# Sorted experts of a vision transformer: twelve 128-row tiles become nine units of two 64-row tiles

### What does this kernel compute?

```python
def _moe(x, Wg, bg, W1, b1, W2, b2):            # 592 tokens x 192, E = 8, FF = 768
    gates = jax.nn.softmax(xt @ Wg + bg, axis=-1)
    top1 = jnp.argmax(gates, axis=-1)
    for e in range(E):
        h = jax.nn.gelu(xt @ W1[e] + b1[e], approximate=False)
        y = h @ W2[e] + b2[e]
        out = jnp.where((top1 == e)[:, None], y, out)

h = tok(x)                                      # patch embedding
h = h + attn_and_moe(layernorm(h), ...)         # the sorted experts
h = h + ffn(layernorm(h), ...)                  # 8 dense experts, top 2 weighted
h = h + attention(layernorm(h), ...)
h = h + soft_slots(layernorm(h), ...)           # 64 slots, each with its own 192x768 and 768x192 weights
```

### Which lines change?

The tile has 64 rows, of which there are at most 17; two tiles make a unit of 128 rows, with a weight set each. The products of the two are issued in turn, each with 64 stationary columns, into the two halves of the output's partitions. Eight weight places replace two, three in each of the slot weights' first places and two beside them, so the first slot group's loads go behind the gather, into the dense loop. The first weights are kept as 128 and 65 rows (64 and the bias) in place of 96 and 97, the second ones with six consecutive rows per partition. All sorted rows are loaded ahead of the units, and the loops are written out. Four small loads bring the layer norm's columns in the 128+64 split.

```diff
-RT = 128
+RT = 64
 NRT = (NTOK + NE * (RT - 1)) // RT
+UNITS = (NRT + 1) // 2
+UR = 2 * RT
+RING = 8
+KA, KB = 128, D - 128
...
-        w2d = w["L0_attn_W2"].rearrange("e (m p) d -> e p m d", m=FT)
+        w2d = w["L0_attn_W2"].rearrange("e (p m) d -> e p m d", m=FT)
...
+            for i, n in enumerate(("ln2_g", "ln2_b")):
+                v = w[f"L0_attn_{n}"].unsqueeze(1)
+                load(sp, lnx[:, i, 0:1], v[0:KA], "ld_small")
+                load(sp, lnx[0:KB, i, 1:2], v[KA:D], "ld_small")
...
-            for q in range(QP):
-                fc1_load(sp, 0, q, 0)
-            fc2_load(sp, 0, 0)
...
+            for i in range(3):
+                subtile_load(i)
+            sp.wait_ge(sem("scattered"), 16 * TT)
+            rows_of = xsorted.rearrange("(k p) d -> p k d", p=UR)
+            load(sp, xs[:, 0:2], rows_of[:, 0:2], "ld_xs_first")
+            for i in range(3, 5):
+                subtile_load(i)
+            load(sp, xs[:, 2:], rows_of[:, 2:], "ld_xs_rest")
+            for i in range(5, RING):
+                subtile_load(i)
+            for p in range(UNITS):
+                nxt = [i for i in (2 * p + RING, 2 * p + RING + 1) if i < NRT]
+                ex = [expert_of(sp, i) for i in nxt]
+                if nxt:
+                    sp.wait_ge(sem("up_mm"), 2 * p + 2)
+                    for i, e in zip(nxt, ex):
+                        w1_load(sp, i, e)
+                    sp.wait_ge(sem("moe_y_mm"), p + 1)
+                    for i, e in zip(nxt, ex):
+                        w2_load(sp, i, e)
+                sp.wait_ge(sem("y_out"), p + 1)
+                load(sp, ysorted[p * UR:p * UR + UR], ys[:, p], "st_sorted")
...
+            for q in range(2):
                 fc1_load(sp, 0, q, 0)
...
+            for e in range(NE - 2):
+                sp.wait_ge(sem("ffn_z"), e * 4 + 4)
+                down_load(sp, e % 2, e + 2)
+                sp.wait_ge(sem("ffn_y_mm"), e * TT + TT)
+                up_load(sp, e % 2, e + 2)
+                if e < 2:
+                    fc1_load(sp, 0, e + 2, 0)
+                else:
+                    fc2_load(sp, 0, 0, (e - 2) * GS // 4, (e - 1) * GS // 4)
...
+            def up(p):
+
+                pe.wait_ge(sem("xk"), p + 1)
+                pe.wait_ge(sem(f"ld_w1_{p % (RING // 2)}"), (48 if 2 * p + 1 == NRT else 96) + 96 * (2 * p // RING))
+                for n in range(2):
+                    for k in range(2):
+                        rows = (KA, KB + 1)[k]
+                        for u in range(min(2, NRT - 2 * p)):
+                            ins = mm(ps[RT * u:RT * u + RT, n, 0:384], xk[0:rows, p % 2, k, RT * u:RT * u + RT],
+                                     w1r[(2 * p + u) % RING][0:rows, k, 384 * n:384 * n + 384], k == 0, k == 1)
+                    ins.then_inc(sem("up_mm"), 1)
...
+            for p in range(UNITS):
+                h_transposes(p)
+                if p + 2 < UNITS:
+                    x_transposes(p + 2)
+                if p + 1 < UNITS:
+                    up(p + 1)
+                down(p)
             keep_clock(1, 19)
```

More of the change, by code:

```diff
@@ L52 @@
 for _name, _n in (("ident", 128), ("sel", 128), ("kmask", HH), ("vmask", IPT), ("eye", S), ("cos", HD),
-                  ("sin", HD), ("bmask", TT * B), ("rev", NE), ("pmask", 2), ("mhalf", 8), ("valid", 1), ("level", LEVELS),
-                  ("lower", NE * NE), ("tile", NRT), ("before", TR), ("ones", TR)):
+                  ("sin", HD), ("bmask", TT * B), ("rev", NE), ("pmask", 2), ("mhalf", 8), ("valid", 1),
+                  ("lower", NE * NE), ("before", TR), ("ones", TR), ("level", LEVELS), ("tile", NRT)):
     CONSTS[_name] = (_at, _at + _n)
@@ L131, in carve @@
             return (wa, wb)[which][0:parts, lo:lo + n]
-        w1r = carve(0, KH + 1, 2 * 2 * FF).rearrange("p (u k f) -> p u k f", u=2, k=2)
-        w2r = carve(0, 128, 2 * FT * D).rearrange("p (u m d) -> p u m d", u=2, m=FT)
+        WSET = 2 * FF + FT * D
+        spare = carve(0, 128, 2 * WSET)
+        wset = [fc1[:, 0, WSET * i:WSET * i + WSET] for i in range(3)]
+        wset += [fc2[:, 0, WSET * i:WSET * i + WSET] for i in range(3)]
+        wset += [spare[:, WSET * i:WSET * i + WSET] for i in range(RING - 6)]
+        w1r = [s[:, 0:2 * FF].rearrange("p (k f) -> p k f", k=2) for s in wset]
+        w2r = [s[:, 2 * FF:].rearrange("p (m d) -> p m d", m=FT) for s in wset]
         wproj = carve(0, 128, KT * D).rearrange("p (k d) -> p k d", k=KT)
@@ L153, in vit_tower @@
         ohT = carve(1, 128, NPAD)
[L156 to L163, removed]
+        xs = carve(1, UR, UNITS * D).rearrange("p (u d) -> p u d", u=UNITS)
+        xk = carve(1, 128, 2 * 2 * UR).rearrange("p (v k n) -> p v k n", v=2, k=2)
+        hs = carve(1, UR, FF)
+        hk = carve(1, 128, FT * UR).rearrange("p (m n) -> p m n", m=FT)
+        ys = carve(1, UR, UNITS * D).rearrange("p (u d) -> p u d", u=UNITS)
+        zeros = carve(1, UR, D)
+        krot, ktmp, kq = (carve(0, TR, TT * HD).rearrange("p (t d) -> p t d", t=TT) for _ in range(3))
+        order = carve(1, TR, NCONST - NKEEP)
         before, ones = order[:, 0:TR], order[:, TR:2 * TR]
+        level, tile_number = order[:, 2 * TR:2 * TR + LEVELS], order[0:1, 2 * TR + LEVELS:]
         count = carve(1, TR, NE * LEVELS).rearrange("p (e l) -> p e l", e=NE)
@@ L172, in vit_tower @@
         row_sum = carve(1, TR, TT)
-        zT = (hT[:, 0:ZT, :], hs.rearrange("p u f -> p (u f)")[:, 0:ZT * NPAD].rearrange("p (m n) -> p m n", m=ZT))
+        zT = (hT[:, 0:ZT, :], xs.rearrange("p u d -> p (u d)")[:, 0:ZT * NPAD].rearrange("p (m n) -> p m n", m=ZT))
         rT = hT[0:KH, ZT, :]
@@ L192, in vit_tower @@
         lnv = sb("lnv", [KH, 4, 2])
+        lnx = sb("lnx", [128, 2, 2])
         nw = sb("nw", [TR, D])
@@ L203, in vit_tower @@
         tile_expert = sb("tile_expert", [1, NRT], I32)
-        xsorted = nc.dram_tensor("xsorted", (NRT * RT, D), F32).ap()
-        ysorted = nc.dram_tensor("ysorted", (NRT * RT, D), F32).ap()
+        xsorted = nc.dram_tensor("xsorted", (UNITS * UR, D), F32).ap()
+        ysorted = nc.dram_tensor("ysorted", (UNITS * UR, D), F32).ap()
         fb1 = sb("fb1", [128, 2, FF])
@@ L275, in rowb @@
             return v.unsqueeze(0).broadcast_to([n, v.shape[0]])
-        w1d = w["L0_attn_W1"].rearrange("e (k p) f -> e p k f", k=2)
-        w2d = w["L0_attn_W2"].rearrange("e (m p) d -> e p m d", m=FT)
+        w2d = w["L0_attn_W2"].rearrange("e (p m) d -> e p m d", m=FT)
         downd = w["L0_ffn_down_w"].rearrange("e (c p) f -> e p c f", c=3)
@@ L286, in vit_tower, with w1_load, w2_load @@
         fb2d = w["L1_ffn_fc2_bias"].rearrange("(g s) f -> g s f", s=GS)
[L289 to L297, removed]
+        N_ATT0, N_SMALL = 6, 28
+        def w1_load(sp, i, e):
+            s = i % RING
+            wide = w["L0_attn_W1"][bass.ds(e, 1)].rearrange("o k f -> k (o f)")
+            load(sp, w1r[s][:, 0], wide[0:KA], f"ld_w1_{s // 2}")
+            load(sp, w1r[s][0:KB, 1], wide[KA:D], f"ld_w1_{s // 2}")
+            load(sp, w1r[s][KB:KB + 1, 1], w["L0_attn_b1"][bass.ds(e, 1)], f"ld_w1_{s // 2}")
+        def w2_load(sp, i, e):
+            s = i % RING
+            load(sp, w2r[s], w2d[bass.ds(e, 1)].rearrange("o p m d -> p (o m) d"), f"ld_w2_{s // 2}")
         def expert_of(sp, tile):
@@ L314, in fc1_third, with fc2_load @@
             load(sp, fc1v[:, u, q0:q1, c, :], fc1t[g, c][:, q0:q1, :], f"ld_fc1_{u}")
[L316 to L320, removed]
+        def fc2_load(sp, u, g, lo=0, hi=GS):
+            for i in range(lo, hi):
+                par, slot = i // QP, i % QP * 2 + i // QP
+                load(sp, fc2[:, u, slot * FT * D:(slot + 1) * FT * D], fc2d[g, slot], f"ld_fc2_{u}_{par}")
         def bias1_load(sp, u, g):
@@ L406, in _ @@
             load(sp, order, consts[0:TR, NKEEP:], "ld_order")
-            for u in range(2):
-                load(sp, xsorted[u * NRT // 2 * RT:(u + 1) * NRT // 2 * RT].rearrange("(k p) d -> p k d", p=RT),
-                     zeros.rearrange("p (k d) -> p k d", d=D), f"st_sorted_{u}")
+            load(sp, xsorted.rearrange("(k p) d -> p k d", p=UR), bcast(zeros, 1, UNITS), "xsorted_zero")
             for u in range(2):
@@ L415, in _ @@
                 bias2_load(sp, u, u)
-            for q in range(QP):
-                fc1_load(sp, 0, q, 0)
-            fc2_load(sp, 0, 0)
[L421 to L453, removed]
+            sp.wait_ge(sem("tile_expert"), 1)
@@ new lines, in subtile_load @@
+            def subtile_load(i):
+                e = expert_of(sp, i)
+                w1_load(sp, i, e)
[8 more added lines that the diff above has]
+            load(sp, xs[:, 2:], rows_of[:, 2:], "ld_xs_rest")
@@ new lines, in _ @@
+            for tt in range(TT):
+                sp.wait_ge(sem(f"moe_back{tt}"), 16)
+            for q in range(2):
+                fc1_load(sp, 0, q, 0)
+            for e in range(NE - 2):
[7 more added lines that the diff above has]
```

(96 more changed lines are left out.)

### Where does the old version spend its time?

One profiled execution on the slowest core, in us unless ns is written; L12 is line 12 of the kernel. 1 busy time (PEld: TensorE's weight loads), 2 busy tenths in 40 slices (PEclk: granted clock), 3 DMA queues, 4 the chain that ended last, 5 costly groups with the idle time before them and its releaser, 6 DMA issues.

```text
span 490.5 us, 7926 instructions
## 1 busy us (share of the span) xinstructions
PE 381.1 (78%) x2878; PEld 270.0 (55%) x2878; DVE 153.3 (31%) x421; ACT 121.7 (25%) x268; POOL 88.3 (18%) x168
## 2 busy tenths in 40 slices
PE   1964357999999947999956989587999968585765
PEld 1643354577777535878744666354665535262533
DVE  1259741011111243334284574773011001010001
ACT  2220200445432015222201456223122202020110
POOL 2033114000000610000013680404031301030000
PEclk9987558799999968899985999959999989798979
DMA  8247995678894101131236000632999999999992
GB/s 219 44 83 206 401 377 137 175 220 238 241 241 123 38 9 33 50 94 50 64 121 266 0 2 2 226 160 74 408 410 418 411 417 415 413 418 409 415 408 61
DMA packets 45816, 104.23 MB, mean 212 GB/s; under 512 B 8486, under 2 KB 29206, under 8 KB 42210
## 3 DMA queue, kind: packets, MB, share of 16 engines
q1 hardware_dynamic: 44258, 103.00, 59.3%
q0 software_dynamic: 1536, 0.93, 0.9%
HBM read 100.63 MB, written 3.27 MB: 212 GB/s over the span
## 4 chain that ended last, share of the span: by engine, by line
PE 43%; SPq 21%; DVE 11%; DMA 10%; POOL 5%; issue 5%; ACT 3%; POOLq 0%; ACTq 0%; DVEq 0%
PE ps L517 37%; SPq L271 20%; DMA fc<-in_L_ffn_fc_weight 4%; DMA fc<-xsorted 3%; POOL rs L1493 2%; DMA fc<-in_x 2%; POOL xsorted L1541 1%; POOL t L1547 1%; PE ps L531 1%; PE ps L724 1%; SPq L300 1%; DMA xsorted<-t,place 1%; DMA t<-ysorted,place 1%; DVE a L1026 1%; PE ps L705 1%
## 5 line engine op out<-in xcount | busy, mean ns | idle before, releaser
L517 PE MATMUL ps<-fc 128*111 128x192 f32 (+5 forms) x544 | 118.1, 384 | 4.6 <-DVE shared L1194 2.9
L517 PEld LDWEIGHTS ps<-fc 128*111 128x111 f32 (+5 forms) x544 | 86.2, 183 | 30.5 <-issue 7.6
L517 PE MATMUL ps<-fc,shared 128*32 128x192 f32 (+3 forms) x1280 | 78.9, 391 | 28.6 <-DMA fc<-in_L_ffn_fc_weight 23.1
L517 PEld LDWEIGHTS ps<-fc,shared 128*32 128x32 f32 (+2 forms) x1280 | 42.3, 117 | 61.9 <-issue 43.8
L531 PE MATMUL ps<-cst,t 111*96 111x111 f32 x48 | 10.3, 396 | 31.0 <-DVE t L957 27.0
L1473 ACT ACTIVATE shared<-ps 128x384 f32<-128x384 f32 x16 | 7.0, 488 | 108.5 <-PE ps L517 108.5
L1292 DVE COPY shared<-ps 128x333 f32<-128x333 f32 x8 | 4.0, 506 | 90.3 <-PE ps L882 90.3
L1152 DVE SCALAR_TENSOR_TENSOR a<-ps,shared,a 111x192 f32<-111x192 f32 x48 | 20.0, 417 | 33.6 <-PE ps L517 33.4
L1492 POOL TENSOR_SCALAR ve<-mv 111x3 f32<-111x3 f32 x14 | 2.8, 199 | 142.9 <-DVE mv L945 142.1
L517 PE MATMUL ps<-xT,fc 64*128 64x296 f32 x192 | 26.9, 428 | 0.0
L1582 POOL TENSOR_TENSOR shared<-shared,cst 111x128 f32<-111x128 f32 x48 | 17.6, 402 | 48.1 <-PE ps L882 48.1
(11 more groups left out here) (217 smaller groups left out, 474.2 us busy)
## 6 DMA issues: line engine op xcount, KB each, us to landing
fc<-in_L_ffn_fc_weight SPq DMA_DIRECT2D x64, 576.0 KB, 18.8
fc<-in_L_ffn_fc_weight SPq DMA_DIRECT2D x28, 1152.0 KB, 17.7
fc<-in_L_attn_W SPq DMA_DIRECT2D x24, 576.0 KB, 4.9
fc<-in_L_ffn_down_w SPq DMA_DIRECT2D x16, 192.0 KB, 3.2
fc<-in_L_ffn_fc_weight SPq DMA_DIRECT2D x2, 1536.0 KB, 8.0
fc<-in_x SPq DMA_DIRECT2D x4, 432.0 KB, 8.8
fc<-in_L_ffn_up_w SPq DMA_DIRECT2D x8, 192.0 KB, 2.4
fc<-in_L_ffn_fc_weight SPq DMA_DIRECT2D x2, 768.0 KB, 11.9
```

The costliest lines, as they stand in the source:

```text
L517: return pe.matmul(o, l, r, start=start, stop=stop, **k)
```

### How fast was the old version?

| | |
|---|---|
| median of three runs | 493.18 us (490.4 to 494.79) |
| profiled execution, its time | 492.37 us |
| profiled execution, its span | 490.5 us |
| TensorE busy | 381.1 us (78% of the span) |
| VectorE, ScalarE, GpSimd busy | 153.3, 121.7, 88.3 us |
| bytes moved | 104.23 MB, 212 GB/s over the span |
| chain that ended last | TensorE 43%, SyncE's queue 21%, VectorE 11%, transfers 10% |

### Did it help?

Run time went up by 1.9%.

The changed kernel takes 503.06 us (median of four runs), against 493.37 us before: a ratio of 1.0194, with a 95% interval from 1.0131 to 1.0257. It is slower, by 1.3 to 2.6%, where 481.5 us were forecast. Runs of one kernel spread over 5 to 12 us here, with granted clocks that differ, so the stages are read from the traces and the medians serve for the whole.

A forecast was written before the change was run, and what follows sets the result against it. TensorE's products were taken to pace the sorted experts' loop, with weights barely ahead. From 493.2 us, minus 15 (loop), plus 2 (small loads), plus 1.5 (stalls) gave about 481.5 us, range 474 to 489 us.

The forecast's parts named there:

- Two 64-column tiles side by side cost what one 128-row tile does: Sorted experts' products on TensorE: two 64-column tiles stream side by side, so a unit costs about 5.5 us.
- Nine units make the loop about 56 us, 15 us saved: Sorted experts' loop: nine units replace twelve tiles, about 50 us plus 3 to 5 us unhidden links; 15 us saved.
- 20 MB come near 406 GB/s from 71 us on: Sorted experts' weight loads: 17 sets take about 52 us, barely ahead of the products; 1 to 2 us of stalls.
- The turn that the forecast started from: Sorted experts' loop before the change: a turn of two tiles, 11.1 us, TensorE busy 11.03 us of it.
- The rival that was named: Sorted experts' weights still at 240 GB/s: 84 us, loop ends near 159 us, kernel 496 us; slower by over 1%: 0.06.
- The four small column loads cost 2 us: Four more small loads go ahead of the wait that ScalarE leaves at 34.99 us, with little slack: plus 2 us.
- The slot weights fit into the dense loop: First slot group's weight loads, moved into the dense loop, whose queues are mostly empty: no cost in the sum.
- All behind shifts: Stages behind the sorted experts move with them, the slot stage bound by its loads as before; no term of its own.

### Why was the prediction wrong?

**Main cause: the smaller tiles bought nothing, because their weights, and the rows queued among them, come too late, and the edits that make room for them cost time elsewhere.** The sorted experts took 71.7 us before and 68.5 after, and counted from the scatter of their rows 88.3 and 89.6 us. With the first eight weight sets fetched ahead of the routing (with fixed experts, so that those tiles compute with the wrong one) the loop took 59.2 us, and the kernel 487.0 us, 4.3 less than before the change, where the change as it stands takes 9.7 more. With the slot loads behind the dense loop and the column loads off the shared semaphore as well, the loop took 56.5 us and the kernel 483.4 us, 8.0 less than before.

Point by point:

- *Two 64-column tiles side by side cost what one 128-row tile does, 5.5 us a unit.* Right: 5.91 us. The 40 records of a unit's two products took 4.76 us, where 40 records of two whole-width tiles took 9.24 before. "TensorEngine Tiling (Array Packing)" of the Trainium skill, section Key Properties, says that different tiles can load weights and multiply in parallel; the trace agrees (4.76 against 9.24 us).
- *Nine units make the loop about 56 us, 15 us saved.* Right only where the weights are there: 56.5 us were measured with the first eight sets ahead and the two other edits, 68.5 us as the change stands. The first product began 7.8 us later, 3.5 of them from the small loads and 3.1 from the scatter, whose rows could be loaded 16.2 us after its start (13.1 before); that the weight loads in the queues held it up is argued, not shown. Two waits inside the loop came on top, 3.20 us for rows and 2.39 us for first weights. Behind each the clock granted to TensorE was 0.50 (105.2 to 110 and 142 to 146 us), its 1.2 GHz level, instead of 1.00: 2.1 and 3.4 us more for the same 40 records.
- *20 MB come near 406 GB/s from 71 us on, so 1 to 2 us of stalls.* This is the step that failed: the supply was mis-sized. With the queues full the loop's stretch moved 279 to 322 GB/s, and the loop took 12 us more than the 56.5 that it takes when the first eight sets are there. The forecast took the rate of the slot stage, because the experts' rows would be 3 KB and longer. But row length does not decide it: before the change, 3 KB rows came at 409 GB/s in the slot stage and at 252 GB/s as the experts' first weights, the queues full in both. The turn that the forecast started from said so too: 239 GB/s at a DMA share of 0.86 is 278 GB/s at a full one (an estimate). Why the experts' weights come slower stays open; splitting the first weights into 96 and 96 rows left the rate (504.0 us), and a layout over all 128 partitions was not tried. Besides, the queues stood empty from 60 to 72 us, since every load waits for the expert's number. The rival that was named, 240 GB/s and no gain, came nearest, with 496 us; slower by over 1% had been given a chance of 0.06. Loading the other rows ahead of further weights moved most of the wait to the weights (502.2 us).
- *The four small column loads cost 2 us.* Mis-sized, 3.5 us: with the four behind the other small loads and on a semaphore of their own, ScalarE's first columns start at 35.2 us instead of 38.5 (35.0 before), and the scatter 3.5 us earlier.
- *The slot weights fit into the dense loop, whose queues are mostly empty.* Wrong, and put at nothing in the sum, where it cost 6.0 us: in a queue that is empty on average a small load still waited behind a big one. The dense experts' loads were issued behind 1.18 MB of slot weights and landed after they were wanted: 4.04 us of waits and a slower product behind the last. With the slot loads moved behind the loop it took 52.0 us again instead of 58.0. "DMA: Bandwidth & Descriptors" of the Trainium skill, section Queues, rings and completion order, says that a DMA engine takes the descriptors of one ring in order; the trace agrees: the dense experts' bias load of 1 KB landed 6.2 us after its issue at the median (200 to 246 us), 2.7 us before the change.
- *All behind shifts, the slot stage bound by its loads.* Right: 409 to 418 GB/s in its full slices, 408 to 418 before.

The ledger of the two profiled runs, by what is late after the change: scatter 3.4 us; last result of the sorted experts 4.6; start of the dense experts 1.5 (the products ahead of them ran at a higher clock than before); last dense product 7.5; first product of the slot weights 8.8; end 10.9. So in these two traces the small loads (3.4 us) and the dense loop (6.0 us) are nearly the whole slowdown, and the loop's missing 15 us are why nothing pays for them. Either of the two put right alone moved the whole by 1 to 2 us against before, within the spread of the runs. The last 2 to 3 us, lower clock around the start of the slot stage (its first product 5.46 us instead of 4.08), were seen in the kernel with all three edits too (5.77 us), and not in the one with only the weight sets ahead (4.08 us); whether the change causes them stays open, and is no part of the explanation.

### What carries over to other kernels?

A smaller tile saves padded rows and costs weight traffic: where weights can be asked for only after a data-dependent step, lay the bytes on the time from that step to the last use, at the rate that these very loads reach in the trace while the queues are full, and not at the best rate of another stage. Loads that are moved into a stage with idle queues must stand behind, not ahead of, that stage's own next loads. Loads put ahead of others that share their semaphore can delay everything that waits on it.

### What was not expected of the hardware?

Rows of the same 3 KB came at two rates with full queues: 409 GB/s in the slot stage, 252 GB/s as the experts' first weights before the change. After it the experts' loads alternated between about 240 and 400 GB/s, whether the first weights were split 128 and 64 or 96 and 96. They alternated too, between about 200 and 370 GB/s, when eight sets came alone. The cause was not found.

A wait of 2.39 us cost 3.4 us more behind it through the granted clock (8.13 instead of 4.76 us), so the wait's own length was less than half of its price. The price varies: in other runs the same 40 records took 6.45 us behind a wait of 2.35 us, and 4.76 us as always behind waits of 1.60 and 1.66 us.
